# Convolution and both edge updates on sorted blocks of cells, with sender rows picked by TensorE

**Profiler page.** One profiled execution on the slowest core, in us unless ns is written; L12 is line 12 of the kernel. 1 busy time (PEld: TensorE's weight loads), 2 busy tenths in 40 slices (PEclk: granted clock), 3 DMA queues, 4 the chain that ended last, 5 costly groups with the idle time before them and its releaser, 6 DMA issues. The chain is left out here.

```text
span 26407.0 us, 491755 instructions
## 1 busy us (share of the span) xinstructions
PE 17622.7 (67%) x153668; PEld 14235.5 (54%) x153668; DVE 16522.1 (63%) x40476; ACT 3967.3 (15%) x9501; POOL 17455.1 (66%) x13565
## 2 busy tenths in 40 slices
PE   1566666666577677775677777765666666659797
PEld 0555555555355555554455555544444444448787
DVE  1777777777466666665555555554565565556565
ACT  0111111111122222221111111111111111111111
POOL 0788888888288888883777777764888888811010
PEclk9655555555555555555777777776777677765555
DMA  2122222222133333332444444432333333324444
GB/s 82 46 49 49 49 50 50 50 49 48 41 88 87 88 88 88 88 88 60 122 128 128 127 129 127 129 112 69 88 86 88 88 86 88 88 61 151 124 151 132
DMA packets 2640363, 2333.33 MB, mean 88 GB/s; under 512 B 1813225, under 2 KB 2329069, under 8 KB 2611119
## 3 DMA queue, kind: packets, MB, share of 16 engines
q1 hardware_dynamic: 1619138, 1374.98, 17.7%
q0 software_dynamic: 709280, 493.29, 10.0%
q10 hardware_dynamic: 311776, 463.05, 5.5%
HBM read 1705.87 MB, written 609.53 MB: 88 GB/s over the span
## 5 line engine op out<-in xcount | busy, mean ns | idle before, releaser
L994 POOL DMA_INDIRECT e_w_g<-send,e_w_src x6600 | 8148.2, 1235 | 2864.0 <-issue 1979.7
L1384 POOL DMA_INDIRECT records<-e_sort_rec,e_sort_index x3300 | 4776.8, 1448 | 1681.8 <-issue 1673.9
L710 POOL DMA_INDIRECT e_w_g<-y,e_w_src x3300 | 4064.7, 1232 | 1422.4 <-issue 1371.5
L1023 DVE TENSOR_TENSOR e_w_pick<-e_w_dst,e_w_row_ids 125x384 f32<-125x384 int32 x1100 | 567.6, 557 | 3738.8 <-PE e_ps_st L1164 3683.3
L1979 POOL DMA_INDIRECT e_s_spill<-g,e_s_lists x220 | 276.4, 1256 | 2808.0 <-DVE e_s_values L1864 2229.6
L1945 PE MATMUL e_s_g<-e_s_parts,e_s_pick 128*128 128x16 bf16 x65340 | 1782.5, 174 | 325.6 <-DVE e_s_values L1861 223.2
L1945 PEld LDWEIGHTS e_s_g<-e_s_parts,e_s_pick 128*128 128x128 bf16 x65340 | 1761.6, 104 | 355.6 <-DVE e_s_values L1861 244.1
L1124 PE MATMUL e_ps_h<-ident,e_w_g 125*128 125x125 f32 x3300 | 747.0, 384 | 1685.8 <-DMA e_w_g<-send,e_w_src 1001.9
L1702 PE MATMUL e_sort_acc<-e_sort_thirds,e_sort_hot 128*128 128x48 f32 x7260 | 1574.6, 414 | 362.1 <-DVE e_sort_hot L1541 362.1
L1702 PEld LDWEIGHTS e_sort_acc<-e_sort_thirds,e_sort_hot 128*128 128x128 f32 x7260 | 1556.9, 332 | 394.5 <-DVE e_sort_hot L1541 394.5
L1124 PEld LDWEIGHTS e_ps_h<-ident,e_w_g 125*128 125x128 f32 x3300 | 609.1, 271 | 2016.4 <-DVE e_w_spread L1034 1410.3
(11 more groups left out here) (477 smaller groups left out, 37325.2 us busy)
## 6 DMA issues: line engine op xcount, KB each, us to landing
e_w_row<-in_dst SPq DMA_DIRECT2D x550, 750.0 KB
e_s_rows<-rows_d SPq DMA_DIRECT2D x220, 1088.0 KB, 5.3
e_s_hot<-hots_d SPq DMA_DIRECT2D x220, 560.0 KB, 3.6
e_w_g<-send,e_w_src POOLq DMA_INDIRECT x6600
unit_t<-e_w_state_t ACTq DMA_DIRECT2D x275, 375.0 KB
full_states<-e_w_full ACTq DMA_DIRECT2D x275, 375.0 KB
e_w_state<-unit_t SPq DMA_DIRECT2D x275, 375.0 KB
e_w_full<-full_states ACTq DMA_DIRECT2D x275, 375.0 KB
```

The costliest lines, as they stand in the source:

```text
L710: pool.indirect_dma_start(G[2 * x + h][:, t, :], None, tables[0][0], bass.IndirectOffsetOnAxis(ap=Jsrc[x][:, h, t:t + 1], axis=0),).then_i ...
L994: pool.indirect_dma_start(G[2 * x + h][:, t, :], None, tables[0][0], bass.IndirectOffsetOnAxis(ap=Jsrc[x][:, h, t:t + 1], axis=0),).then_i ...
L1023: dve.tensor_tensor(pick[2 * x + h][:, :, :], bc3(Jdst[x][:, h, :], [P, S, WIN]), row_ids[x][:, :].unsqueeze(1).broadcast_to([P, S, WIN]), ...
L1384: pool.indirect_dma_start(records, bass.IndirectOffsetOnAxis(ap=index[x][:, t:t + 1], axis=0), rec[x][:, t, :], None,).then_inc(written[x] ...
```

**Timings so far.**

| what | value |
|---|---|
| time, median of 3 | 26405.26 us (26382.13 to 26410.38) |
| profiled execution, time | 26408.88 us |
| profiled execution, span | 26407.0 us |
| PE busy | 17622.7 us (67%), 153668 instructions |
| DVE busy | 16522.1 us (63%) |
| ACT busy | 3967.3 us (15%) |
| POOL (GpSimd) busy | 17455.1 us (66%), 13565 instructions |
| mean granted TensorE clock | 0.64 of full |

**Computes.**

```python
# layer 1: convolution, aggregated by target
x_j = x[src]
msg = jnp.einsum('ea,aoi,ei->eo', edge_attr, weight_matrix, x_j)
aggr = jax.ops.segment_sum(msg, dst, num_segments=num_nodes)
return jax.nn.relu(aggr + bias)
...
# layer 2: D = H = 64
n = _ln(_mlp(node_feat, node_enc_w0, node_enc_b0, node_enc_w1, node_enc_b1), node_enc_g, node_enc_beta)
e = _ln(_mlp(edge_feat, edge_enc_w0, edge_enc_b0, edge_enc_w1, edge_enc_b1), edge_enc_g, edge_enc_beta)
for s in range(S):
    ce = jnp.concatenate([e, n[senders], n[receivers]], axis=-1)
    e = e + _ln(_mlp(ce, edge_blk_w0[s], edge_blk_b0[s], edge_blk_w1[s], edge_blk_b1[s]), edge_blk_g[s], edge_blk_beta[s])
    agg = jax.ops.segment_sum(e.astype(jnp.float32), receivers, num_segments=num_nodes)
    cn = jnp.concatenate([n, agg.astype(n.dtype)], axis=-1)
    n = n + _ln(_mlp(cn, node_blk_w0[s], node_blk_b0[s], node_blk_w1[s], node_blk_b1[s]), node_blk_g[s], node_blk_beta[s])
```

**Patch.** Passes e1, e2 and e3 now go through the same 110 blocks of 35 cells that e4 and e5 already use; the duo loops are removed, and with them their 12 gathers a duo. Sender rows come from a table in SBUF, split into three bf16 parts, by bf16 matmuls with one-hot matrices that VectorE makes; one indirect DMA a block remains, for the spill cell. The convolution multiplies each picked row with the 8 attributes and sums the products by target with float32 matmuls of 128 columns. The encoding of the edges moves from e1 into e2. In e2 three blocks are in flight: encoding of block k, update of block k-1, sums of block k-2. Both normalized states are turned and kept in memory (`states_d`), and e3 reads both as the edge part of its input, without computing them again. In e2 most PSUM tiles have one buffer (NB = 1), in e3 two. In the constants, CELLS = 35, OWN = 33, SPAN = 3, LANES = 128, D = 64, F = 16, A = 8, and PARTS5 cuts the cells into groups of 8, 8, 8, 8 and 3. Waits on semaphores are left out below.

```diff
-            def gathers(d, x, before):
...
-                    for t in range(S):
-                        pool.indirect_dma_start(
-                            G[2 * x + h][:, t, :], None, tables[0][0],
-                            bass.IndirectOffsetOnAxis(ap=Jsrc[x][:, h, t:t + 1], axis=0),
-                        ).then_inc(gathered[2 * x + h], 16)
...
+    def sorted_conv(st, name, table, agg):
+        n_loads = 4
+        PICKED = OWN + 1
+        GROUPS = [(0, 9), (9, 18), (18, 27), (27, PICKED)]
+        WIDENED = [(0, 9), (9, 18), (18, 27), (27, CELLS)]
...
+            def pick_(k, x, h):
+                dve.tensor_scalar(pick[x][:, h, :], rows_[x][:, 0:OWN * LANES], lane_below[:, h:h + 1], None, ALU.is_equal).then_inc(v.sem, 1)
...
+            def products(k, x, before):
+                attr_ = lists_[x][:, LIST_ATTR:LISTS].rearrange("p (c a) -> p c a", a=A)
...
+                for g, (c, e) in enumerate(GROUPS):
...
+                    dve.tensor_tensor(product[x][:, c:e], ps_g[g][:, 0:(e - c) * F].rearrange("p (c f) -> p c f", f=F).unsqueeze(2)
+                                      .broadcast_to([LANES, e - c, A, F]),
+                                      attr_[:, c:e, :].unsqueeze(3).broadcast_to([LANES, e - c, A, F]), ALU.mult).then_inc(s.sem, 1)
...
+            def gather(k, x, before):
...
+                for g, (c0, e) in enumerate(GROUPS):
...
+                    for c in range(c0, e):
+                        to = ps_g[g][:, (c - c0) * F:(c - c0 + 1) * F]
+                        if c < OWN:
+                            for h in range(SPAN):
+                                for r in range(3):
+                                    mm = pe.matmul(to, pick[x][:, h, c * LANES:(c + 1) * LANES], parts[:, SPAN * c + h, r, :],
+                                                   start=h == 0 and r == 0, stop=h == SPAN - 1 and r == 2)
+                        else:
+                            mm = pe.matmul(to, pick_own[x][:, :], window[x][:, :], start=True, stop=True)
+                    mm.then_inc(t.sem, 1)
...
+            def scatter(k, x, before):
...
+                for g, (c0, e) in enumerate(WIDENED):
...
+                    for c in range(c0, e):
+                        mm = pe.matmul(ps_spread[:, 0:LANES], product[x][:, c].rearrange("p a f -> p (a f)"),
+                                       wide[:, c * LANES:(c + 1) * LANES], start=c == 0, stop=c == CELLS - 1)
+                mm.then_inc(m.sem, 1)
...
+                pe.matmul(ps_sum[:, 0:F + 1], shift[x][:, :], merged[1 - x][:, :], start=True, stop=False, skip_group_check=True)
+                for c in range(CELLS):
+                    pe.matmul(ps_sum[:, F + 1:F + 4], hot[x][:, c * LANES // 2:(c + 1) * LANES // 2].bitcast(FP8),
+                              weights_[x][:, c, :], start=False, stop=False, skip_group_check=True)
...
+                pe.matmul(ps_sum[:, 0:F], spread[:, :], w_conv_rows[:, :], start=False, stop=True, skip_group_check=True).then_inc(m.sem, 1)
...
+            def body(k, x, before):
...
+                pool.indirect_dma_start(spill[x][:, :], None, table,
+                                        bass.IndirectOffsetOnAxis(ap=from_[x][:, 0:1], axis=0)).then_inc(spilled[x], 16)
...
+    def sorted_mlp(st, name, rnd):
+        enc = rnd == 0
+        again = rnd
+        table, recv_, agg = send_d[rnd], recv_d[rnd], agg2[rnd]
+        NG = len(PARTS5)
+        NB = 1 if enc else 2
+        G_ALL = range(NG)
...
+                for h in range(SPAN):
+                    dve.tensor_scalar(pick[p][:, h, 0:(f - c) * LANES], rows_[:, c * LANES:f * LANES], lane_below[:, h:h + 1], None, ALU.is_equal).then_inc(vp.sem, 1)
...
+            def gathered_(k, x, s, before):
+                p = (x + s) % 2
+                n_ = width(s)
...
+                if s < NG - 1:
+                    dve.tensor_copy(g_sb[p][:, 0:n_], ps_g[p % NB][:, 0:n_]).then_inc(vg.sem, 1)
...
+            def hidden0(k, x, s, before):
...
+                for j in pairs(s):
+                    n, q = divmod(PARTS5[s][0] // 2 + j, 8)
+                    r = LANES if n < 2 else 24
+                    mm = pe.matmul(ps_h0[:, j * LANES:(j + 1) * LANES], w_pairs[0:r, q * LANES:(q + 1) * LANES], attr_t[0:r, n * LANES:(n + 1) * LANES],
+                                   start=True, stop=True)
+                mm.then_inc(th.sem, 1)
...
+            def out0(k, x, s, before):
...
+                pe.matmul(ps_o0[:, 0:turned(s)], ones3[:, :], row3["eenc1"][:, 0:turned(s)], start=True, stop=False)
+                for j in pairs(s):
+                    mm = pe.matmul(ps_o0[:, j * LANES:(j + 1) * LANES], act0[(x + s) % 2][:, j * LANES:(j + 1) * LANES], W["eenc1"][:, :],
+                                   start=False, stop=j == pairs(s)[-1])
+                mm.then_inc(to.sem, 1)
...
+            def first_(k, x, s, before):
+                c = PARTS5[s][0]
...
+                for j in pairs(s):
+                    mm = pe.matmul(ps_u[:, j * LANES:(j + 1) * LANES], flat2(unit0(x)[:, c + 2 * j:c + 2 * j + 2, :]), ident128[:, :], start=True, stop=True)
+                mm.then_inc(tu.sem, 1)
...
+            def second_(k, x, s, main):
+                c = PARTS5[s][0]
...
+                for j in pairs(s):
+                    mm = pe.matmul(ps_u[:, j * LANES:(j + 1) * LANES], flat2(unit1[:, c + 2 * j:c + 2 * j + 2, :]), ident128[:, :], start=True, stop=True)
+                mm.then_inc(tw.sem, 1)
...
+            def gather(k, x, s, before):
+                c0, e = PARTS5[s]
+                p = (x + s) % 2
...
+                for c in range(c0, e):
+                    here = slice((c - c0) * LANES, (c - c0 + 1) * LANES)
+                    to_ = ps_g[p % NB][:, (c - c0) * D:(c - c0 + 1) * D]
+                    if c < OWN:
+                        for h in range(SPAN):
+                            for r in range(3):
+                                pe.matmul(to_, pick[p][:, h, here], parts[:, SPAN * c + h, r, :], start=h == 0 and r == 0, stop=False)
+                    elif c == OWN:
+                        for r in range(3):
+                            pe.matmul(to_, to_hot[p][:, here], window[:, r, 0, :], start=r == 0, stop=False)
+                    for r in range(3):
+                        mm = pe.matmul(to_, to_hot[p][:, here], window[:, r, 1, :], start=c == SPILL and r == 0, stop=r == 2)
+                mm.then_inc(tg.sem, 1)
...
+            def hidden1(k, x, s, before):
+                p = (x + s) % 2
+                n_ = turned(s)
...
+                if enc:
+                    pe.matmul(ps_h1[p % NB][:, 0:n_], w_state[:, :], first_t[p][:, 0:n_], start=True, stop=False, skip_group_check=True)
+                else:
+                    for r in range(2):
+                        pe.matmul(ps_h1[p % NB][:, 0:n_], w_states1[r][:, :], states[p][:, r, 0:n_], start=r == 0, stop=False, skip_group_check=True)
+                for j in pairs(s):
+                    f = min((j + 1) * 2 * D, width(s)) - j * 2 * D
+                    mm = pe.matmul(ps_h1[p % NB][0:f, j * LANES:(j + 1) * LANES], g_sb[p][:, j * 2 * D:j * 2 * D + f], ident128[:, :], start=False,
+                                   stop=j == pairs(s)[-1], skip_group_check=True)
+                mm.then_inc(tH.sem, 1)
...
+            def out1(k, x, s, before):
+                p = (x + s) % 2
...
+                pe.matmul(ps_o1[p % NB][:, 0:turned(s)], ones3[:, :], row3[f"eblk1_{rnd}"][:, 0:turned(s)], start=True, stop=False)
+                for j in pairs(s):
+                    mm = pe.matmul(ps_o1[p % NB][:, j * LANES:(j + 1) * LANES], act1[p][:, j * LANES:(j + 1) * LANES], W[f"eblk1{rnd}"][:, :],
+                                   start=False, stop=j == pairs(s)[-1])
+                mm.then_inc(tO.sem, 1)
...
+            def sums(k, x, s, before):
+                c0, e = PARTS5[s]
...
+                for c in range(c0, e):
+                    mm = pe.matmul(ps_sum[:, 0:2 * D if enc else D], wide[s][:, (c - c0) * LANES:(c - c0 + 1) * LANES], units_of(x, c),
+                                   start=c == 0, stop=False, skip_group_check=True)
+                mm.then_inc(ts.sem, 1)
...
+            def carry(k, x, before):
...
+                pe.matmul(ps_sum[:, 3 * D:4 * D], shift[:, :], merged[1 - x][:, :], start=False, stop=False, skip_group_check=True)
+                for c in range(CELLS):
+                    mm = pe.matmul(ps_sum[:, 2 * D:2 * D + 1], hot[x][:, c * LANES // 2:(c + 1) * LANES // 2].bitcast(FP8), ones_lane16[:, :],
+                                   start=False, stop=c == CELLS - 1, skip_group_check=True)
+                mm.then_inc(ts.sem, 1)
...
+            def body(k, x, before):
+                y = 1 - x
+                new, main, out_ = enc and inside(k), mains(k, before), outs(k, before)
+                if new:
+                    attr_(k, x, before)
+                for s in range(NG + 3):
```

(85 more changed lines are left out.)

1324 lines of the change are left out of this document (738 added, 586 removed).

**Effect.** The kernel now needs 5.0% more time.

The changed kernel takes 27,713.57 us (median of 4, 27,678.54 to 27,737.26) against 26,402.32 us before: a ratio of 1.0497, with a 95% interval of 1.0479 to 1.0515. It is 1.3 ms slower; the forecast was 24,950 us. The profiled execution has a span of 27,676.8 us against 26,407.0 us.

The account below looks back on a forecast made before the run. GpSimd's gathers were taken to bound e1, e2 and e3 (15.3 ms), TensorE afterwards: 2.3 + 6.6 + 5.0 = 13.9 ms, so 1.4 ms less, 24,950 us, with 8 chances in 10 for 23,300 to 27,300 us.

Parts of the forecast that it names:

- That GpSimd's gathers bound the three changed passes: In the convolution and both edge updates: POOL busy about 80%, 5.1 ms of gathers a pass; removing them makes TensorE the bound.
- The price of TensorE's work in e2: In a block of the first edge update: 165 float32 matmuls at 0.265 us (44 us), 405 picks at some 35 ns (14 us).
- 2 to 3 us of the rest and of bubbles: In a block of the first edge update: everything beyond float32 and picking matmuls, within 60 us a block, 6.6 ms.
- VectorE and ScalarE stay at about half of TensorE's time: In the edge updates: both engines stay at about half of TensorE's 60 us and 46 us a block.
- e1 at 21 us a block, 2.3 ms: Convolution pass: picking matmuls at 27 ns, plus 35 float32 matmuls of 128 columns and more VectorE work.
- e3 at 46 us a block, 5.0 ms: Second edge update: 108 float32 matmuls a block (29 us) and the same picks as the first edge update.
- The strongest slower way: TensorE's clock stays near 0.5 to 0.77: kernel about 29,300 us; chance of slower by over 0.2%: 0.23.

Follow-up runs that it names:

- e4: A pass of the kernel, not a run: 11.4 us a block in the changed kernel; with 70 bf16 matmuls a block added to it, 17.9 us.

**Why the prediction was wrong.**

The forecast was 24,950 us, faster; measured were 27,713.57 us, slower by 5.0%. The main cause is the order of ScalarE's work in the first edge update, the pass e2: TensorE waited 9.7 us of each block's 77 us for one copy there.

**That GpSimd's gathers bound the three changed passes (the convolution e1, the edge updates e2 and e3), and that TensorE takes over: right.** GpSimd was busy 80% of each pass before, and is busy 1 to 6% now; TensorE is busy 75 to 87% of each, more than any other engine.

**The price of TensorE's work in e2: near, its parts too high.** The forecast took 0.265 us for a float32 matmul of 128 columns without pauses and 35 ns for a picking matmul of 64 columns, 58 us a block for both kinds. The trace has groups of four float32 matmuls starting 0.89 to 0.99 us after one another at the upper clock level, 0.22 to 0.25 us a matmul, and 29 ns for a picking matmul (12 in 0.35 us). With ScalarE's copy moved ahead, TensorE was busy 58.0 us a block; that this equals the forecast is in part luck, as it holds the rest of the block's work too, at a mean clock of 0.95.

**"2 to 3 us of the rest and of bubbles" in a block of e2, that is, for all else that TensorE does there and for its pauses: this step failed, and it is the main cause of the result.** TensorE sat idle 13.9 us a block (1,532 us in 110 blocks), and its busy time was 63.3 us at a mean clock of 0.90, against 58.0 us at 0.95 once the main wait was gone; a block took 77 us, the pass 8.49 ms instead of the 6.6 ms forecast and the 5.1 ms before. Most of the idle time is one wait, 9.7 us a block: both states are turned (transposed) into the same PSUM bank, and ScalarE's copy of the first stood behind an activation that waits for TensorE and behind a widening, which in one block of the trace cost 2.3 us three times and 1.55 and 1.22 us in the other two groups. With only that copy moved ahead in ScalarE's order the kernel took 26,262.3 us, 1,451 us less, and ended 0.5% below the kernel before. That one order decides the sign of the result. The rest was mis-sized too: even then TensorE was idle 5.9 us a block (650 us), and ten bias matmuls of 0.2 to 0.3 us and 35 matmuls of one column (0.88 us) make some 3.8 us of other work, an estimate from their starts. That VectorE and ScalarE stay at about half of TensorE's time was true (27 and 26 us a block in e2 beside 63 us) and no answer to the question: an engine that is busy a third of the time held up another five times a block by the order of its instructions.

**e1 at 21 us a block, 2.3 ms: too low, 26.4 us and 2.90 ms.** Left out of the sum was that TensorE's loop, 1,632 matmul and weight-load instructions for two blocks, is fetched anew in each turn (3.7 transfers of 16.4 KB a block, 3.6 us a block of idle time in which TensorE waited for no other engine that the profile shows); waits for VectorE and ScalarE took another 2.9 us a block. With a third of the picks left out, 1,236 instructions, the transfers all but vanished (7 in 1,800 us) and a block took 19.0 us: of the 7.4 us gained, the picks account for 2.7. With 70 matmuls a block added to e4 and e5, the two passes of the last layer, they ran equal loops of 1,624 instructions: e4, fetched anew, took 17.9 us a block, and e5, which was not, took 13.2 us. The Trainium skill, page "Runtime: NRT & Kernel Launch", section "Instruction fetch mechanics", has instructions arrive in blocks of 16 KiB; by that, the transfers here (31.05 MB in 1,895) agree. The same section of the Trainium skill calls the cost of crossing such a block's boundary mostly hidden. Here, with picking matmuls of 27 ns, e1's trace has a wait of 3.68 us right behind 127 matmuls and their weight loads, 254 instructions; the measurement decides.

**e3 at 46 us a block, 5.0 ms: near, 47.9 us and 5.27 ms.** TensorE's idle time put down to "issue", 385.8 us in 4,800 us, 3.9 us a block, is larger than the difference; that it is the fetching there too was not tried.

**The strongest slower way, that the clock stays at 0.5 to 0.77 of full, is not what happened.** It was 0.90 in e2 and 0.92 in e3 (0.69 in e1). When the copy was moved and the clock in e2 rose to 0.95, the busy time of a block fell by 5.3 us; the larger part was lost to waits, which the forecast did not name as a way to a slower end.

Without that wait the forecast would still have been too low: with ScalarE's copy moved ahead the kernel is 1.3 ms above 24,950 us, some 0.4 ms of it in e2, 0.6 ms in e1 and 0.3 ms in e3, and 0.13 ms below the kernel before instead of 1.4 ms.

What stays open: with the copy moved ahead, e2 still takes 7.03 ms where it took 5.1 ms before, and TensorE is busy 91% of these 7.03 ms. Leaving out the float32 matmuls of the moved-in encoding then gave back 0.48 ms of that. How the rest divides between the picks, the turns, the sums and the smaller waits was not tried. Before, the encoding lay in e1 beneath gathers that bound the pass.

**What to carry to other kernels.**

When work moves from one engine to another, the sum of durations on the new engine is a floor and not the time: go through each in-order engine's list and ask what stands ahead of an instruction that another engine waits for. A PSUM bank that two products share makes the copy of the first urgent, and copies that free a bank belong ahead of work that waits for newer input. In e1, and in e4 with matmuls added, a loop that was fetched anew in each turn showed as "issue" idle time together with instruction transfers in the DMA queues; look for both before a loop body is made longer, as e2 had 7 transfers a block and only 1.6 us of such waits.

**What the runs showed of the hardware.**

Idle time of TensorE cost twice here: with ScalarE's copy moved ahead, 882 us of it went in e2, and 587 us of busy time with it, the mean granted clock going from 0.90 to 0.95; with float32 matmuls left out while the waits stayed, the clock was 0.85. In the changed kernel e4, nearly all picks of 16 columns, ran at a granted clock of 0.50 with TensorE busy 91% of the stretch. And of two copies of a loop of 1,624 instructions, one was fetched anew in its pass (249 transfers in 1,000 us of e4, with 70 matmuls a block added to it) and the other was not (22 in the whole of e5).
